# A routed-expert stage with the second up product and three tiles of the first down product ahead of the picks

### What is the reference?

```python
modality_ratio = text_strength / (vision_strength + 1e-08)      # sums of |h| over two parts of the tokens
gate_scores = softmax(concat([h, modality_ratio]) @ gate_w + gate_b)      # three experts
top_val, top_idx = top_k(gate_scores, 2)
top_val = top_val / (sum(top_val) + 1e-08)
pre = einsum('bsd,edf->ebsf', h, w1) + b1
act = stack([tanh(pre[0]), gelu(pre[1]), silu(pre[2])])
expert_out = einsum('ebsf,efd->ebsd', act, w2) + b2
for i in range(2):
    j = top_idx[:, 0, i]            # the picks of token 0 hold for its whole batch row
    moe_out = moe_out + top_val[..., i:i + 1] * expert_out[j, batch_idx]
x = x + tanh(g_ffn[3]) * moe_out
```

### What was edited?

TensorE's order becomes gate, up(0) with the totals after its second tile, up(1), three tiles of down(0), picks, the wait for the coefficients, the fourth tile of down(0), and then up(2), down(1), down(2) as before. The picks' matmul moves to bank 7, and tiles 0 and 1 of down(0) wait until banks 4 and 5 have been read. In up(0) each tile waits for the sums of |h| that read its bank. ScalarE and GpSimd interleave the splits of the weights with the activations; the Exp stands behind the activations of expert 0 and one weight copy.

```diff
 pool:
-                for n, i in enumerate([6] + order[1:]):
-                    ...
-                for n in range(E * M):
-                    ...
+                weights_lo(6)
+                weights_lo(2)
+                act_lo(0)
+                weights_lo(1)
+                weights_lo(4)
+                act_lo(1)
+                weights_lo(3)
+                weights_lo(5)
+                act_lo(2)
 scalar:
-                for i in order[1:2]:
-                    w.scalar_hi(act, i)
-                act.wait_ge(sub_done, 1)
-                act.activation(s[:], s[:], ACT.Exp).then_inc(exp_done, 1)
-                for i in order[2:]:
-                    w.scalar_hi(act, i)
-                act.wait_ge(small, 80)
-                for n in range(E * M):
-                    ...
+                act.wait_ge(small, 80)
+                w.scalar_hi(act, 2)
+                act_hi(0)
+                w.scalar_hi(act, 1)
+                act.wait_ge(sub_done, 1)
+                act.activation(s[:], s[:], ACT.Exp).then_inc(exp_done, 1)
+                w.scalar_hi(act, 4)
+                act_hi(1)
+                w.scalar_hi(act, 3)
+                w.scalar_hi(act, 5)
+                act_hi(2)
 tensor, up(e):
                         if n >= M:
                             pe.wait_ge(act_done, n - M + 1)
+                        else:
+                            pe.wait_ge(abs_done, 4 * (m + 1))
                         ...
                         last.then_inc(pre_done, 1)
+                        if n == 1:
+                            totals()
+                def totals():
+                    pe.wait_ge(abs_done, 4 * DC)
+                    pe.matmul(c.bank(4, DC * 4), c.ones[:], absum[:].rearrange("p d n -> p (d n)"),
+                              start=True, stop=True).then_inc(tot_done, 1)
+                def first_picks():
+                    pe.wait_ge(pick_done, 1)
+                    pe.wait_ge(sel_done, 2)
+                    pe.matmul(c.bank(7, 2 * NT * E), row0[:], picks[:].rearrange("p i t e -> p (i t e)"),
+                              start=True, stop=True).then_inc(pick_rep, 1)
 tensor, down(e):
                     for t in range(NT):
+                        if e == 0 and t == NT - 1:
+                            first_picks()
+                            pe.wait_ge(coef_done, 1)
+                        elif e == 0:
+                            pe.wait_ge(sub_done if t == 1 else tot_read, 1)
 tensor, the order:
-                pe.wait_ge(abs_done, 4 * DC)
-                pe.matmul(c.bank(4, DC * 4), ...).then_inc(tot_done, 1)
                 up(0)
-                pe.wait_ge(pick_done, 1)
-                pe.wait_ge(sel_done, 2)
-                pe.matmul(c.bank(6, 2 * NT * E), ...).then_inc(pick_rep, 1)
                 up(1)
-                pe.wait_ge(coef_done, 1)
                 down(0)
```

More of the change, by code:

```diff
@@ L1563, in routed_experts @@
                        "exp_done", "picks_done", "picks_repeated", "coef_done"))
-    pre_done, act_done, a_hi, a_lo, out_done, x_done = (
-        S(n) for n in ("pre_done", "act_done", "act_hi", "act_lo", "out_done", "x_done"))
+    tot_read, pre_done, act_done, a_hi, a_lo, out_done, x_done = (
+        S(n) for n in ("totals_read", "pre_done", "act_done", "act_hi", "act_lo", "out_done", "x_done"))
     with ExitStack() as st:
@@ L1573, in routed_experts @@
         _, gw = w.add("gate_w", [P, DC, E])
-        order = [0, 2, 1, 4, 3, 5]
+        order, split = [0, 2, 1, 4, 3, 5], [6, 2, 1, 4, 3, 5]
         sb = lambda name, shape, dt=F32: c.sb(f"l3f_{name}", shape, dt, st)
@@ L1605, in _, with weights_lo, act_lo @@
                 ln.gpsimd(pool)
-                for n, i in enumerate([6] + order[1:]):
+                def weights_lo(i):
                     raw, hi, lo, _ = w.items[i]
-                    pool.wait_ge(w.hi_done, n + 1)
+                    pool.wait_ge(w.hi_done, split.index(i) + 1)
                     pool.tensor_tensor(lo[:], raw[:], hi[:], ALU.subtract).then_inc(w.lo_done, 1)
-                for n in range(E * M):
[L1611 to L1614, removed]
+                def act_lo(e):
+                    for m in range(M):
+                        n = e * M + m
+                        pool.wait_ge(a_hi, n + 1)
+                        pool.tensor_tensor(aT[e % 2][1][:, m, :], af[n % 2][:], aT[e % 2][0][:, m, :], ALU.subtract)\
+                            .then_inc(a_lo, 1)
+                weights_lo(6)
[7 more added lines that the diff above has]
+                act_lo(2)
             @block.scalar
@@ L1627, in _, with act_hi @@
                                            accum_out=absum[:, d, n:n + 1]).then_inc(abs_done, 1)
-                for i in order[1:2]:
-                    w.scalar_hi(act, i)
+                def act_hi(e):
+                    for m in range(M):
+                        n = e * M + m
+                        act.wait_ge(pre_done, n + 1)
+                        if n >= 2:
+                            act.wait_ge(a_lo, n - 1)
+                        act.activation(af[n % 2][:], c.bank(m), (ACT.Tanh, ACT.Gelu, ACT.Silu)[e],
+                                       bias=b1[:, e, m:m + 1]).then_inc(act_done, 1)
+                        act.wait_ge(act_done, n + 1)
+                        if e == 2:
+                            act.wait_ge(out_done, NT)
+                        act.activation(aT[e % 2][0][:, m, :], af[n % 2][:], ACT.Copy).then_inc(a_hi, 1)
+                act.wait_ge(small, 80)
+                w.scalar_hi(act, 2)
+                act_hi(0)
+                w.scalar_hi(act, 1)
                 act.wait_ge(sub_done, 1)
                 act.activation(s[:], s[:], ACT.Exp).then_inc(exp_done, 1)
-                for i in order[2:]:
-                    w.scalar_hi(act, i)
-                act.wait_ge(small, 80)
-                for n in range(E * M):
[L1636 to L1645, removed]
+                w.scalar_hi(act, 4)
[3 more added lines that the diff above has]
+                act_hi(2)
             @block.vector
@@ L1670, in _ @@
                 dve.wait_ge(small, 80)
-                link(dve.reduce_sum(tot[:], c.bank(4, DC * 4).rearrange("p (d n) -> p n d", d=DC), AX.X))
+                dve.reduce_sum(tot[:], c.bank(4, DC * 4).rearrange("p (d n) -> p n d", d=DC), AX.X).then_inc(tot_read, 1)
+                dve.wait_ge(tot_read, 1)
                 link(dve.tensor_scalar(ratio[:], tot[:, 0:4:2], 1.0 / (VIS * D), 1e-8, ALU.mult, ALU.add))
@@ L1700, in _ @@
                 dve.wait_ge(pick_rep, 1)
-                link(dve.tensor_copy(pick0[:], c.bank(6, 2 * NT * E).rearrange(
+                link(dve.tensor_copy(pick0[:], c.bank(7, 2 * NT * E).rearrange(
                     "p (i b t e) -> p i b t e", i=2, b=NB, t=2)[:, :, :, 0, :]))
@@ L1756, in _ @@
                 last.then_inc(gate_made, 1)
-                pe.wait_ge(abs_done, 4 * DC)
-                pe.matmul(c.bank(4, DC * 4), c.ones[:], absum[:].rearrange("p d n -> p (d n)"),
-                          start=True, stop=True).then_inc(tot_done, 1)
                 up(0)
-                pe.wait_ge(pick_done, 1)
-                pe.wait_ge(sel_done, 2)
-                pe.matmul(c.bank(6, 2 * NT * E), row0[:], picks[:].rearrange("p i t e -> p (i t e)"),
-                          start=True, stop=True).then_inc(pick_rep, 1)
                 up(1)
-                pe.wait_ge(coef_done, 1)
                 down(0)
```

### What did one profiled run look like?

One profiled execution on the slowest core, in us unless ns is written; L12 is line 12 of the kernel. 1 busy time (PEld: TensorE's weight loads), 2 busy tenths in 40 slices (PEclk: granted clock), 3 DMA queues, 4 the chain that ended last, 5 costly groups with the idle time before them and its releaser, 6 DMA issues. The chain is left out here.

```text
span 1764.4 us, 27805 instructions
## 1 busy us (share of the span) xinstructions
PE 1577.8 (89%) x9749; PEld 965.2 (55%) x9880; DVE 1102.9 (63%) x2061; ACT 1038.9 (59%) x1874; POOL 1103.4 (63%) x782
## 2 busy tenths in 40 slices
PE   2788999999999999689889999999976899999668
PEld 0366666666666654344555555555533877764323
DVE  7446666666666675582577777777744575657463
ACT  1338877777778775331365666666641486768241
POOL 6527868677686776443577877678643376657261
PEclk9898999999999999899999999999998999999879
DMA  3214555464554546500245543444441166547500
GB/s 119 113 61 104 129 106 141 89 152 127 106 140 90 115 109 130 185 22 13 95 115 134 136 130 79 133 132 96 102 90 60 46 145 143 115 84 148 170 41 24
DMA packets 245611, 188.32 MB, mean 107 GB/s; under 512 B 23729, under 2 KB 237105, under 8 KB 238305
## 3 DMA queue, kind: packets, MB, share of 16 engines
q1 hardware_dynamic: 241104, 148.27, 36.1%
q10 hardware_dynamic: 4368, 38.28, 5.9%
HBM read 76.35 MB, written 1.05 MB: 44 GB/s over the span
## 5 line engine op out<-in xcount | busy, mean ns | idle before, releaser
L926 POOL TENSOR_TENSOR l1x_probs<-l1x_exp,l1x_probs 128x768 bf16<-128x768 f32 x128 | 233.0, 1829 | 89.2 <-ACT l1x_probs L685 89.1
L926 POOL TENSOR_TENSOR l2x_probs<-l2x_exp,l2x_probs 128x512 bf16<-128x512 f32 x128 | 163.6, 1282 | 68.9 <-ACT l2x_probs L685 68.7
L677 ACT ACTIVATE l1x_exp<-psum,l1x_exp_bias,l1x_q_scale 128x768 f32<-128x768 f32 x128 | 126.6, 989 | 112.9 <-DVE l1x_exp_bias L856 112.5
L31 PE MATMUL psum<-round_weights_hi,context_T_hi 128*128 128x256 bf16 (+1 forms) x640 | 173.9, 272 | 9.7 <-PEq L1467 6.1
L677 ACT ACTIVATE l2x_exp<-l2x_exp,l2x_exp_bias 128x512 f32<-128x512 f32 x128 | 92.3, 721 | 150.4 <-DVE l2x_exp_bias L850 149.7
L854 DVE TENSOR_REDUCE l1x_score_max<-psum 128x1 f32<-128x768 f32 x128 | 121.9, 953 | 92.2 <-PE psum L33 92.1
L33 PE MATMUL psum<-round_weights_hi,context_T_lo 128*128 128x256 bf16 (+1 forms) x640 | 173.8, 272 | 0.0
L32 PE MATMUL psum<-round_weights_lo,context_T_hi 128*128 128x256 bf16 (+1 forms) x640 | 173.8, 272 | 0.0
L936 POOL TENSOR_TENSOR round_weights_lo<-round_weights,round_weights_hi 128x1024 bf16<-128x1024 f32 (+1 forms) x60 | 124.3, 2075 | 66.0 <-ACT round_weights_hi L710 65.9
L926 POOL TENSOR_TENSOR l3x_probs<-l3x_exp,l3x_probs 128x768 bf16<-128x768 f32 x64 | 116.4, 1823 | 48.5 <-ACT l3x_probs L685 48.4
L873 DVE STREAM_TRANSPOSE l1x_prob_blocks<-l1x_probs 128x768 f32<-128x768 f32 x128 | 124.2, 970 | 28.6 <-POOL l1x_probs L926 28.4
(11 more groups left out here) (379 smaller groups left out, 4747.9 us busy)
## 6 DMA issues: line engine op xcount, KB each, us to landing
l1x_pT<-l1x_prob_blocks SPq DMA_DIRECT2D x512, 96.0 KB, 2.3
l2x_pT<-l2x_prob_blocks SPq DMA_DIRECT2D x512, 64.0 KB, 2.0
l3x_pT<-l3x_prob_blocks SPq DMA_DIRECT2D x256, 96.0 KB, 2.3
round_weights<-l_qkv_dram ACTq DMA_DIRECT2D x12, 1536.0 KB, 6.0
l1x_wo_raw<-l_wo_dram ACTq DMA_DIRECT2D x7, 1024.0 KB, 8.2
l2x_wo_raw<-l_wo_dram ACTq DMA_DIRECT2D x7, 1024.0 KB, 8.3
round_weights<-l_qkv_dram SPq DMA_DIRECT2D x4, 1536.0 KB, 10.4
l3f_w_raw<-l_w_dram SPq DMA_DIRECT2D x6, 1024.0 KB, 12.8
```

Source lines behind the costliest of these rows:

```text
L31: pe.matmul(out, lh, rh, start=first, stop=False)
L677: act.activation(E[:], E[:] if self.rope else c.ps[:, lo:hi], ACT.Exp, bias=self.bias[:, i:i + 1], scale=scale, accum_out=self.sums[:, i:i ...
L926: pool.tensor_tensor(low, self.E[u % 3][:], high, ALU.subtract).then_inc(self.p_lo, 1)
```

### What were the times without the change?

| what | value |
|---|---|
| median of three runs | 1766.47 us (1765.92 to 1767.67) |
| the profiled execution | 1766.18 us, span 1764.4 us |
| stage of the routed experts | from 1659 us of the span to the end |
| TensorE, 1680 to 1690 us | 7.73 us busy of 10, granted clock 1.00 |
| TensorE, 1690 to 1700 us | 0.00 us busy of 10, granted clock 0.61 |
| TensorE, 1710 to 1720 us | 9.95 us busy of 10, granted clock 1.00 |
| VectorE's last addition to x | 1759.11 us, takes 0.75 us |
| ScalarE's high part of one 128x2048 weight piece | 1.90 us |
| ScalarE's activation and high part of one 128x512 tile | 0.67 us and 0.63 us |

### What was expected?

TensorE was taken to bound the stage, less holes of 4.32 and 15.43 us. Its last matmul was to end at 1751.0 instead of 1758.4 us, so 1766.5 - 7.4 = 1759.1; predicted 1759 us, range 1754 to 1762.

### Faster or slower?

The edit hardly moved the run time (-0.38%).

The changed kernel takes 1760.03 us (median of 7 runs, 1758.62 to 1762.78) against 1766.47 us before; the ratio is 0.9962 (95% interval 0.995 to 0.9974), so it is faster by 6.4 us. The profiled execution took 1760.03 us, with a span of 1758.2 us.

What follows compares the result with a forecast made beforehand.

Steps and rivals of the forecast that it cites:

- The three tiles of the first down product: TensorE in the last stage: 36 matmuls of down(0) at 0.22 us fill it until 1704.8 us.
- The second hole: TensorE before the picks and coefficients: idle about 10 us again, until picks, copy and five products end near 1714.7 us.
- one per GpSimd piece: VectorE's small operations pass one per GpSimd split or activation piece, the last ones behind the last two splits, ending 1712.4.
- The earlier start of the first up product: TensorE's up(0) begins when w1 is split, at 1673.5 us instead of 1676.1, with the clock still low.
- The slower one: Small operations and splits delay each other, GpSimd's last split ends 9 us later at 1721.4; time near 1768 us.
- The faster one: VectorE's row is through before the last two splits, TensorE does not stop; near 1749 us, one chance in ten.
- A term that was mis-sized: End of TensorE's last matmul in the stage: 1751.0 us instead of 1758.4, 7.4 us earlier.
- every restart: TensorE after a hole: matmuls step by 0.43 us, later about 0.22, so each restart costs some 2.5 us more.

### Why was the prediction right?

The forecast was 1759 us, and 1760.03 us was measured. The main cause of the gain is that TensorE's idle time in its two holes of the last stage, 19.75 us, fell to 11.18 us: products that need no coefficients stand where it had waited 15.43 us for the picks, and the first up product no longer waits for the totals. This is 8.6 of the 9.0 us by which the stage of the routed experts, from its first load to the last addition to x, got shorter (99.85 to 90.85 us); a shorter restart at the low clock is the rest.

- **What was forecast to fill the hole did fill it.** The three tiles of the first down product were to end near 1704.8 us. They ended at 1707.0 us of a span whose last stage begins 2.8 us later, so at 1704.2 on the scale of the kernel before. TensorE was busy 9.95 of 10 us from 1690 to 1700, where it had been idle.
- **The second hole was forecast, and its cause is shown.** VectorE's small operations were said to pass one per GpSimd piece, the last of them behind the last two weight splits, with the coefficients at 1714.7 us. They were ready at 1716.05, or 1713.25 on the scale before: two operations on four elements took 4.04 and 3.97 us. With the last two splits held back until the coefficients were made, the same operations took 0.23 and 0.16 us, the wait for the picks went, and the kernel took 1751.8 us. With Exp moved one weight copy earlier instead, VectorE's values were ready 8.3 us earlier in the stage, but two of the coefficients' products stood 2.72 and 3.98 us behind the same splits, and the coefficients came only 1.2 us earlier (1759.6 us): it is the splits, far more than the late start of the row, that set the end.
- **Why one per piece.** The Trainium skill (SBUF — State Buffer, section "Who interferes with whom") says that VectorE and GpSimd share one pair of ports to this memory, and that the second of them to start waits for the whole instruction of the first, if VectorE's has two inputs there while GpSimd's reads it, or is a tensor_scalar in a mode of two ports, while a reduction does not contend. The traces agree: in the changed kernel a TENSOR_TENSOR on 12 elements took 3.79 us beside a split and a TENSOR_REDUCE 0.17 us, and with Exp moved a copy from PSUM took 0.17 us beside one. A TENSOR_SCALAR on 4 elements took 4.04 us; in which mode it ran no trace shows.
- **The earlier start of the first up product was forecast at 2.6 us and gave 2.0.** Its second matmul came 15.09 us into the stage instead of 17.08. The split of the first expert's weights, which it waits for, ended 14.63 us into the stage, where 14.2 had been assumed, because the load landed later. With the totals put back ahead of it that second matmul came 17.06 us into the stage again, and the kernel took 1763.1 us; by the ratios to the kernel before, this is about 1.9 us slower than the changed kernel, with intervals that overlap.
- **The interleaving is part of the cause.** With TensorE's new order alone the kernel took 1765.4 us, 0.9986 of the kernel before instead of 0.9962: TensorE then waited 10.3 us for activations that stood behind all splits.
- **The two cases that the forecast set aside.** The slower one, in which the splits and the small operations stretch each other by 9 us, did not occur: a pair of splits took 8.07 to 8.10 us, against 16.13 us for four before. The faster one, in which VectorE's row is through before the last two splits and the time is near 1749 us, did not occur by itself either; holding the splits back made it, at 1751.8 us.
- **A term that was mis-sized.** The stage was to gain 7.4 us and gained 9.0. The coefficients came 1.4 us sooner than assumed (1713.25 against 1714.7), since the last split ended 1.3 us sooner, and the restart behind them cost 2.2 instead of 2.6 us. Most of the 1.3 us is there from the first up product on, which ended 1.0 us sooner than assumed (1688.8, so 1686.0 on the scale before, against 1687): every restart had been given some 2.5 us, and the one ahead of this product cost 1.45 us, as it had cost 1.3 in the kernel before. The stages ahead of the routed experts, which the forecast held still, ended 2.8 us later in the profiled execution, so that the total came within 1 us of the forecast is in part luck. No run shows a reason for the later start in the change: in the five profiles of the changed kernel and its variants, with the same instructions ahead of it, the stage began anywhere from 1659.8 to 1664.3 us. All five lie later than the one profile of the kernel before (1659.3), and one is too few to say whether that is chance.

### What carries over to other kernels?

When two engines block each other, a row of small dependent operations is priced by the number of the other engine's pieces that it meets, not by its own 0.17 us each: here moving two 4 us splits behind it gave another 9.7 us in the stage, where the whole reordering had given 9.0. Put long pieces that nobody waits for yet behind the row that somebody waits for. Filling a hole on the main engine needs products whose inputs are made in time as well, so the feeding engines have to be reordered with it.

### What did the runs show of the hardware that was not expected?

- The cost of a restart of TensorE differed for nearly the same work. At the start of the first up product, behind 2.0 to 4.3 us of idle time, 7 matmuls took 2.81 and 2.96 us in the profiles before and after until the step was 0.22 us, which is 1.3 and 1.45 us over the 0.216 us each at 2.4 GHz (the first record is missing in both; its start is taken 0.43 us ahead of the second's). In the other four profiles 11 to 13 matmuls took 4.64 to 5.41 us, which is 2.3 to 2.6 us over: 4.95 us for 12 with the last splits held back, though its edit lies behind this place. After the changed kernel's wait of 7.25 us for the picks the granted clock was 0.52 from 1710 to 1720 us (1.2 GHz for nearly all of it); with the last splits held back, where only a wait of 1.27 us was left there, it was 1.00.
- GpSimd is held up too. With the last splits beside VectorE's additions to x, the pair took 8.55 us instead of 8.07, and two activation pieces behind them 3.16 instead of 2.27 us.
- An addition of a PSUM tile and an SBUF tile took 0.69 us beside a split, as without one, while the next operation, with two SBUF inputs, stood 3.94 us.
